# Moving attention rows by transfers in place of TensorE transposes in a two-layer attention and expert kernel

### What is the reference?

```python
q = (x @ q_w + q_b).reshape(B, N, H, hd).transpose(0, 2, 1, 3)
kv = (cond @ kv_w + kv_b).reshape(B, condN, 2, H, hd)
k = kv[:, :, 0].transpose(0, 2, 1, 3)
v = kv[:, :, 1].transpose(0, 2, 1, 3)
attn = jnp.einsum('bhnd,bhmd->bhnm', q * scale, k)
attn = jax.nn.softmax(attn, axis=-1)
out = jnp.einsum('bhnm,bhmd->bhnd', attn, v)
out = out.transpose(0, 2, 1, 3).reshape(B, N, C)
return out @ proj_w + proj_b
...
x = x + _L0_xattn_ref(_layernorm(x, axis=-1), ctx_768, ...)
x = x + _L0_ffn_ref(_layernorm(x, axis=-1), ...)
x = x + _L1_xattn_ref(_layernorm(x, axis=-1), ctx_768, ctx_768, ...)
x = x + _L1_ffn_ref(_layernorm(x, axis=-1), ...)
```

### What does the change do?

The transposes of the attention output are taken out, with the division on tokens and ScalarE's copies. After each unit SyncE moves the four rows of sums from `osb` to a tile of 128 partitions x 16 columns (`move_attn`), and the 4 x 16 output rows to their places in `oT`. VectorE inverts the 16 columns at `kt` 2 (`invert`). SyncE stores the inverses to DRAM (`store_sums`) and reads them back spread over 64 partitions (`spread_sums`). GpSimd multiplies `oT` by them once for every two units (`divide`), and the projection waits for that. The loads of the next block's query parts are split: the first two are issued at the end of unit `g` 1, the rest among the new transfers of unit `g` 2.

```diff
...
@@ -171,9 +172,9 @@
         rest = sb("rest_of_high_part", [P, 2, 512])
         osb = sb("attn_T", [P, 512])
         browT = osb[0:NBC, 2 * P:3 * P]
-        otok = sb("attn_tokens", [P, 4, C])
+        oden = sb("inverse_sums_spread", [P, 512])
+        dcol = sb("sums_in_columns", [P, 16])
         oT = sb("attn_normed_T", [P, NC, 512])
-        rden = sb("denominators", [P, 4, 4])
         mpart = sb("max_of_chunks", [P, 2, 16, 4])
         mwork = sb("max_work", [P, 2, 3, 16])
         mparts = sb("max_parts", [P, 2, 3 * 16], BF16)
...
@@ -408,11 +410,12 @@
                                  parts[:, part, :, :]).then_inc(s_jst, 16)
                 sp.wait_ge(s_jst, jst.next(48))
 
-            def stack_q(vb, apart=True):
+            def stack_q(vb, r0, r1, apart=True):
 
                 b = vb % QB
                 q0 = (vb & 1) * (H * 512)
-                for r, part in enumerate(QPART):
+                for r in range(r0, r1):
+                    part = QPART[r]
                     if apart and r > 0:
                         sp.wait_ge(s_qstack, 96 * vb + 16 * r)
                     sp.dma_start(Qs[HD * r:HD * (r + 1), q0:q0 + H * 512].rearrange("p (h q) -> p h q", h=H),
...
@@ -470,6 +473,34 @@
                 sp.wait_ge(s_xa, 2 * (QB + b) + 2)
                 sp.dma_start(out_dram[:, 4 * b:4 * b + 4, :], xs[:, 4 * b:4 * b + 4, :]).then_inc(s_xout, 16)
 
+            def move_attn(u):
+
+                vb, g = u // G, u % G
+                sp.wait_ge(s_osb, u + 1)
+                for j in range(4):
+                    sp.dma_start(dcol[32 * j:32 * (j + 1), :],
+                                 osb[32 * j + HD:32 * j + HD + 1, :].rearrange("a (n q) -> a n q", q=16)).then_inc(s_dcol, 16)
+                if g == 0 and vb > 0:
+                    sp.wait_ge(s_pj, 2 * vb)
+                p0 = g % 2 * 64
+                for j in range(4):
+                    sp.dma_start(oT[p0 + HD * j:p0 + HD * (j + 1), g // 2, :], osb[32 * j:32 * j + HD, :]).then_inc(s_omove, 16)
+
+            def store_sums(u):
+                sp.wait_ge(s_dinv, u + 1)
+                if u > 0:
+                    sp.wait_ge(s_omove, 80 * u + 64)
+                sp.dma_start(d_scr.rearrange("j (n q) -> (j n) q", q=16), dcol[:, :]).then_inc(s_dst, 16)
+
+            def spread_sums(u):
+
+                g = u % G
+                sp.wait_ge(s_dst, 16 * (u + 1))
+                if g % 2 == 0 and u > 0:
+                    sp.wait_ge(s_on, u // 2)
+                p0 = g % 2 * 64
+                sp.dma_start(oden[p0:p0 + 64, :], d_scr.unsqueeze(1).broadcast_to([4, HD, 512])).then_inc(s_omove, 16)
+
             def swap_k(u, old):
 
                 if old == 0:
@@ -481,8 +512,19 @@
             move_rows(0)
             for u in range(NU):
                 vb, g = u // G, u % G
-                if g == 2 and vb + 1 < NB:
-                    stack_q(vb + 1)
+                loads = g == 2 and vb + 1 < NB
+                if u > 0:
+                    move_attn(u - 1)
+                if loads:
+                    stack_q(vb + 1, 2, 3)
+                if u > 0:
+                    store_sums(u - 1)
+                if loads:
+                    stack_q(vb + 1, 3, 4)
+                if u > 0:
+                    spread_sums(u - 1)
+                if loads:
+                    stack_q(vb + 1, 4, 6)
                 if u == FIRST_SWAP:
                     swap_k(u, 0)
                 if g == 1 and vb == 4:
@@ -501,6 +543,8 @@
                         sp.dma_start(wq[:, :, :], L1_xattn_Wq.rearrange("(c p) n -> p c n", p=P)).then_inc(s_wq2, 16)
                 if u + 1 < NU:
                     move_rows(u + 1)
+                if g == 1 and vb + 1 < NB:
+                    stack_q(vb + 1, 0, 2)
                 if (vb, g) in KJOB and KJOB[vb, g][1] >= 6:
                     store_k1(KJOB[vb, g][0])
                 if FIRST_SWAP < u < FIRST_SWAP + G:
@@ -511,6 +555,9 @@
                 sp.dma_start(w2[slot], L1_ffn_W2[e].rearrange("(f p) c -> p f c", p=P)).then_inc(s_wex[slot], 16)
 
             sp.wait_ge(s_sc, 4 * KT * NU)
+            move_attn(NU - 1)
+            store_sums(NU - 1)
+            spread_sums(NU - 1)
             load_expert(0, 0)
             store_x(QB - 1)
             store_normed(QB - 1)
@@ -607,6 +654,12 @@
                     ins = pool.tensor_tensor(xs[:, 4 * b + t, :], xs[:, 4 * b + t, :], xn[:, t, :], ALU.add)
                 ins.then_inc(s_x2, 1)
 
+            def divide(u):
+
+                pool.wait_ge(s_omove, 80 * (u + 1))
+                c = u % G // 2
+                pool.tensor_tensor(oT[:, c, :], oT[:, c, :], oden[:, :], ALU.mult).then_inc(s_on, 1)
+
             z16 = zero[:, 0:1].broadcast_to([P, 16])
 
             def max_parts(u):
@@ -637,6 +690,8 @@
                 vb, g = u // G, u % G
                 if g == 0 and 2 <= vb <= QB + 1:
                     add_expert_bias(vb - 2)
+                if g % 2 == 0 and u > 0:
+                    divide(u - 1)
                 if g == 1 and vb + 1 < NB:
                     low_part()
                 if (vb, g) in KJOB and KJOB[vb, g][1] < 6:
@@ -650,6 +705,7 @@
                     add_bias(vb + 1)
                 if g == 1 and vb > 0:
                     norm("f", vb - 1)
+            divide(NU - 1)
             norm("f", NB - 1)
 
 
...
@@ -891,25 +947,9 @@
                                     start=(kt == 0), stop=(kt == KT - 1), tile_position=(0, 32 * j))
                 ins.then_inc(s_pv, 1)
 
-            osbT_seen = Count()
-
-            def turn_attn():
-                take_misc()
-                pe.wait_ge(s_osb, osbT_seen.next())
-                for t in range(4):
-                    ins = pe.transpose(ps[:, MISC, t * P:(t + 1) * P], osb[:, t * P:(t + 1) * P], ident[:, :])
-                ins.then_inc(s_oTmm, 1)
-                leave_misc(s_on, norm_seen)
-
-            def turn_back(c):
-                take_misc()
-                for t in range(4):
-                    ins = pe.transpose(ps[:, MISC, t * P:(t + 1) * P], otok[:, t, c * P:(c + 1) * P], ident[:, :])
-                ins.then_inc(s_o2, 1)
-                leave_misc(s_oT, oTc_seen)
-
             def project_out(vb, i):
                 take_misc()
+                pe.wait_ge(s_on, 2 * vb)
                 if vb == QB + 1 and i == 0:
                     pe.wait_ge(s_wo2, 16)
                 for t in range(2 * i, 2 * i + 2):
@@ -966,11 +1006,7 @@
                     score(vb, g, kt, 3)
                     items(4)
 
-                    if kt == 1 and u > 0:
-                        turn_attn()
                     if g == 0 and vb > 0:
-                        if kt in (4, 5):
-                            turn_back(kt - 4)
                         if kt in (6, 8):
                             project_out(vb, (kt - 6) // 2)
                     if g == 1 and vb + 1 < NB:
@@ -1031,9 +1067,6 @@
             for u in range(NU):
                 unit(u)
             weigh(NU - 1, KT - 1)
-            turn_attn()
-            turn_back(0)
-            turn_back(1)
             project_out(NB, 0)
             project_out(NB, 1)
             turn_tokens("f", NB - 1, 0)
@@ -1205,12 +1238,6 @@
                         act.wait_ge(s_pv, pv_free.now())
                 act.activation(probs[0:r, par, j, :], ps[0:r, SCB + bank_of(4 * kt + j)[0], :], ACT.Exp, scale=SCALE).then_inc(s_exp, 1)
 
-            o2 = Count()
-
-            def copy_attn_T(c):
-                act.wait_ge(s_o2, o2.next())
-                act.activation(oT[:, c, :], ps[:, MISC, :], ACT.Copy).then_inc(s_oT, 1)
-
             def unit(u):
                 vb, g = u // G, u % G
                 more = u + 1 < NU
@@ -1218,8 +1245,6 @@
                     par = (KT * u + kt) % 2
                     for j in range(2):
                         probabilities(kt, j, par)
-                    if g == 0 and vb > 0 and kt in (5, 6):
-                        copy_attn_T(kt - 5)
                     if g == 1 and vb + 1 < NB:
                         if kt in (3, 4):
                             copy_tokens_T(0, kt - 3)
@@ -1278,8 +1303,6 @@
             copy_rows(0)
             for u in range(NU):
                 unit(u)
-            copy_attn_T(0)
-            copy_attn_T(1)
             act.wait_ge(s_sg, QB - 1)
             act.activation(sg[:, 0:512 * (QB - 1)], sg[:, 0:512 * (QB - 1)], ACT.Sigmoid).then_inc(s_sig, 1)
             copy_tokens_T(1, 0)
@@ -1414,19 +1437,17 @@
                 dve.tensor_reduce(mwork[:, u % 2, 0, :], mpart[:, u % 2, :, :], AX.X, ALU.max).then_inc(s_mm, 1)
 
             pv_seen = Count()
-            oTmm = Count()
-
-            def copy_attn():
+
+            def copy_attn(u):
                 dve.wait_ge(s_pv, pv_seen.next(KT))
+                if u > 0:
+                    dve.wait_ge(s_dcol, 64 * u)
+                    dve.wait_ge(s_omove, 80 * u)
                 dve.tensor_copy(osb[:, :], ps[:, PVB, :]).then_inc(s_osb, 1)
 
```

(30 more changed lines are left out.)

### Where does the old version spend its time?

The page is one execution under the profiler, slowest core; times in us unless marked ns, Lnnn a source line. Parts: engine busy times, 40 slices in busy tenths (PEclk is TensorE's granted clock), DMA queues, the critical chain, the costliest instruction groups (busy, mean ns, idle before and its releaser), DMA issues.

```text
span 1751.4 us, 49490 instructions
## 1 busy us (share of the span) xinstructions
PE 1607.5 (92%) x21412; PEld 736.0 (42%) x21412; DVE 1250.0 (71%) x2768; ACT 1013.6 (58%) x1936; POOL 330.2 (19%) x625
## 2 busy tenths in 40 slices
PE   5699999999999999999999999999999952799997
PEld 2334344343434443444343434434443321466665
DVE  3298888888888888988888889898989317322211
ACT  3127777676777667766777677777767740122221
POOL 5002000220232014112201220032001010242432
PEclk8569999999999999999999999999999975799999
DMA  6940200020002002221210020002000022043531
GB/s 134 137 81 2 51 26 20 2 57 3 21 2 63 3 5 49 48 40 32 53 20 3 14 52 19 2 32 51 3 15 15 2 69 76 25 124 95 130 88 21
DMA packets 58898, 73.71 MB, mean 42 GB/s; under 512 B 8554, under 2 KB 51441, under 8 KB 58546
## 3 DMA queue, kind: packets, MB, share of 16 engines
q1 hardware_dynamic: 52536, 62.15, 15.4%
q0 software_dynamic: 6144, 8.39, 2.7%
HBM read 50.47 MB, written 19.66 MB: 40 GB/s over the span
## 4 chain that ended last, share of the span: by engine, by line
PE 82%; DVE 8%; ACT 3%; issue 3%; DMA 1%; POOL 1%; SPq 1%; POOLq 0%; DVEq 0%
PE ps L844 19%; PE ps L890 19%; PE ps L872 19%; PE ps L1102 6%; PE ps L1121 6%; PE ps L709 6%; DVE max_of_chunks L1408 5%; ACT probs_or_context L1206 3%; PE ps L729 1%; PE ps L750 1%; DMA query_stack<-max_rows 1%; PE ps L900 1%; SPq L427 1%; PE ps L907 1%; POOL x_normed L590 1%
## 5 line engine op out<-in xcount | busy, mean ns | idle before, releaser
L1408 DVE TENSOR_REDUCE max_of_chunks<-ps 128x1 f32<-128x401 f32 x2048 | 1047.5, 567 | 186.6 <-PE ps L844 172.3
L1206 ACT ACTIVATE probs_or_context<-ps 128x512 f32<-128x512 f32 (+1 forms) x1664 | 880.0, 597 | 369.3 <-PE ps L872 364.7
L844 PE MATMUL ps<-key_stack,query_stack 96*32 96x401 bf16 x8192 | 734.1, 344 | 24.7 <-issue 14.8
L872 PE MATMUL ps<-query_stack,key_stack 99*32 99x512 bf16 x6528 | 652.9, 382 | 15.1 <-ACT probs_or_context L1206 9.9
L890 PE MATMUL ps<-probs_or_context,values_and_ones 128*32 128x512 f32 (+1 forms) x3328 | 438.8, 599 | 0.9 <-ACT probs_or_context L1206 0.7
L844 PEld LDWEIGHTS ps<-key_stack,query_stack 96*32 96x32 bf16 x8192 | 227.4, 96 | 411.6 <-DVE max_of_chunks L1408 277.3
L872 PEld LDWEIGHTS ps<-query_stack,key_stack 99*32 99x32 bf16 x6528 | 186.0, 97 | 262.0 <-ACT probs_or_context L1206 102.6
L619 POOL TENSOR_TENSOR max_parts<-zero_column,max_work 128x16 bf16<-128x16 f32 x32 | 7.0, 218 | 861.0 <-DVE max_work L1414 861.0
L1102 PE MATMUL ps<-query_stack,key_stack 128*128 128x512 f32 x256 | 115.8, 607 | 0.7 <-ACT query_stack L1292 0.7
L1121 PE MATMUL ps<-key_stack 128*128 128x256 f32 x512 | 113.5, 380 | 0.0
L1297 ACT ACTIVATE key_stack<-ps,bias_columns 128x512 f32<-128x512 f32 x64 | 44.0, 687 | 119.0 <-PE ps L1102 119.0
(11 more groups left out here) (167 smaller groups left out, 797.5 us busy)
## 6 DMA issues: line engine op xcount, KB each, us to landing
key_stack<-in_L_ffn_W_dram SPq DMA_DIRECT2D x16, 1024.0 KB, 8.5
query_stack<-q_parts_scratch SPq DMA_DIRECT2D x48, 256.0 KB, 4.3
key_stack<-k_parts_scratch SPq DMA_DIRECT2D x48, 200.1 KB, 5.0
q_parts_scratch<-parts SPq DMA_DIRECT2D x24, 256.0 KB, 2.8
k_parts_scratch<-key_stack SPq DMA_DIRECT2D x2, 1200.8 KB, 11.2
k_parts_scratch<-parts SPq DMA_DIRECT2D x9, 256.0 KB, 3.0
out_dram<-x_resident SPq DMA_DIRECT2D x4, 512.0 KB, 3.1
normed_tokens_scratch<-x_normed SPq DMA_DIRECT2D x4, 512.0 KB, 4.2
```

The lines of the kernel that those rows point to most:

```text
L844: ins = pe.matmul(ps[c0:c0 + COLS, bank, 0:MC], Qs[0:MAXROW, q0 + c0:q0 + c0 + COLS], ks[0:MAXROW, h, m0:m0 + MC], start=True, stop=True, ...
L872: ins = pe.matmul(ps[c0:c1, SCB + bank, :], ks[0:ROWS, h, kt * P + c0:kt * P + c1], Qs[0:ROWS, q0:q0 + 512], start=True, stop=True, tile_p ...
L1206: act.activation(probs[0:r, par, j, :], ps[0:r, SCB + bank_of(4 * kt + j)[0], :], ACT.Exp, scale=SCALE).then_inc(s_exp, 1)
L1408: dve.tensor_reduce(mpart[:, u % 2, n // 4, n % 4:n % 4 + 1], ps[:, bank_of(n)[0], 0:MC], AX.X, ALU.max).then_inc(s_mx, 1)
```

### What were the times without the change?

| | before |
|---|---|
| median of 3 runs | 1748.39 (1744.99 to 1754.63) |
| profiled execution: time, span | 1753.15, 1751.4 |
| TensorE busy | 1607.5 (92%) |
| VectorE busy | 1250.0 (71%) |
| ScalarE busy | 1013.6 (58%) |
| GpSimd busy | 330.2 (19%) |
| 300 to 800 us of the span: TensorE, VectorE, ScalarE, GpSimd busy | 486.65, 438.02, 352.75, 95.39 of 500 |
| transposes of `attn_T` (L900), 128 | 21.4 busy |
| transposes of `attn_tokens` (L907), 64 | 11.4 busy |
| TensorE waiting at L750 for `attn_tokens` (L1427) | 7.0 in 7 waits |
| last copy of `attn_T` begins | 1416.75 |
| a row of maxima, issue to landing, least/median/most | 1.7/1.8/3.6 |

### What happened to the run time?

New time over old: 0.9957, so close to no change.

The changed kernel takes 1740.35 us, median of 17 runs (1736.56 to 1745.82), beside 1747.13 (1744.31 to 1754.63) for the kernel before on the same chips. The ratio is 0.9957, 95% interval 0.9945 to 0.9969: 0.43% faster, about 7.5 us (the two medians differ by 6.8).

The account below looks back on a forecast made before the run. TensorE was taken to bound the units, busy 486.65 of 500 us, with VectorE near behind. The terms -33 + 12 + 5 = -16 us gave 1732 us, 8 times in 10 between 1708 and 1756.

Parts of the forecast that it names:

- both places that pay: Three key swaps holding SyncE's queue, counted at 12 us, and the chain behind the last unit, 5 us more.
- three terms of the sum: -33 us in the units, +12 at the key swaps, +5 behind the last unit: -16 us.
- the price of the stops at the key swaps: SyncE held until about 750, sums 6 us late for VectorE, TensorE stopped: up to 18 us, counted as 12.
- The tail behind the last unit: From last copy to projection, 6.3 us before; the new chain takes about 12, so 5 us more.
- The gain in the units: Transposes and waiting for the division off TensorE's path: 39 us in all, counted as 33.
- The transposes' place on TensorE: Four transposes cost TensorE about 0.66 us; 32 turns and 16 turns back give 32 us.
- The waiting for the division: TensorE's waits at L750 for VectorE's division go away: 7.0 us, making 39 us in all.
- the discount: 39 us counted as 33, as VectorE's copy at `kt` 0 has no TensorE work behind it to catch up in.
- The hidden landing of the sums: Four transfers issue in 2.4 us, land 1.8 later, about 4.9 after the copy begins; the inversion's place is 6.9 after.
- the rival with 3 us of waiting in most units: Query loads delay the sums, VectorE waits 3 us or more: 1765 us; slower by over 0.5% was given 0.18.

### Why was the prediction wrong on the size?

The prediction was 1732 us, 16 us faster; measured are 1740.35 and a gain of 7.5 us. The direction and both places that pay were right, and three terms of the sum were too small. The step that failed is the price of the stops at the key swaps: 12 us in the sum, 21.6 measured. The tail behind the last unit, 5 in the sum and 8.3 measured, missed the same way. The gain in the units, 33 in the sum and 38 to 41 measured, missed the other way and hid part of it.

**Main cause of the measured outcome.** TensorE bounds the units, and freeing it of 192 transposes and of waiting for the division is worth 41.4 us there (the 31 intervals from one copy of the attention bank to the next, with the key swaps moved out of the way, beside the kernel before). Most of it is given back in two places. In three units SyncE's in-order queue holds the new transfers of the sums behind a key swap, VectorE stops at the inversion and TensorE behind it: 21.6 us. Behind the last unit the chain of transfers takes 8.3 us more than the transposes did. 41.4 - 21.6 - 8.3 = 11.5 us, less the 1.3 us by which the profiled execution started its units later, is all but 0.2 of the 10.5 us by which the profiled span fell. The medians fell by less, 6.8 us: the profiled execution of the kernel before was 6.0 us above its median. Its last two intervals took 3.9 us more than in the kernel before with only its key swaps moved, with a granted clock of 0.88 and 0.78 in two stretches where the other has 1.00. Beside that other trace the gain in the units is 37.8 us.

**The transposes' place on TensorE: right.** The prediction priced four transposes at 0.66 us from the timeline, 32 us for all 48 groups. The kernel before with nothing but the transposes left out has its 31 intervals between the copies of the attention bank 30.4 us shorter. Those hold 45 of the groups, or 0.68 us each; beside the other trace of the kernel before it is 26.8 us, or 0.60 each.

**The waiting for the division, and the discount: wrong.** 7.0 us of TensorE's waiting for VectorE's division were added, 39 us in all, and then 6 taken off, "since VectorE's copy at `kt` 0 then has no TensorE work behind it to catch up in". Hardly anything had to be taken off: with the key swaps out of the way the units are 41.4 us shorter, 37.8 beside the other trace. TensorE's waiting for VectorE's maxima is then 9.8 us in 18 waits, as before the change, so VectorE's copy holds it up no more than it did. Spare VectorE work of 0.36 us in each of the 32 units took back 1.9 us of the gain. VectorE's busy share of 88% beside TensorE's 97% is the likely reason, which no run tests by itself.

**The hidden landing of the sums: right, outside the swaps.** In most units the four transfers took 2.4 us to issue and the last landed about 1.7 later (the median of these transfers), ahead of the inversion's place. The query loads, split among them, did not delay it: the rival with 3 us of waiting in most units did not come. GpSimd's multiplication was in time for every projection but the last.

**The key swaps: the mechanism right, the size wrong.** The prediction read from the trace before that SyncE is held by a swap until about 750, in three units, and that VectorE then waits 6 us. It waited 6.1 us in the first of them. It then counted 12 us of 18, without a reason for the third that it left out, and put the clock behind the stops at nothing. Measured are 21.6: with the three swaps issued behind the sums, the three intervals fell from 47.85, 48.21 and 47.31 us to 40.38, 39.72 and 40.56, by 22.7 in all, the others rose by 1.1, and the kernel fell from 1740.35 to 1723.28 us. The same move in the kernel before changed nothing (ratio 1.0003). With the swaps in their place and the inversion three `kt` later in two of the three units, those two fell to 39.48 and 40.65 us and the third stayed at 48.32. So it is VectorE's wait, and neither the transfers' traffic nor the queue by itself.

TensorE stood for 5.48, 5.65 and 3.96 us, but the intervals lost 7.5, 8.5 and 6.8. The difference is seen in the granted clock. The stretches below are the stop in the first of the three units, the 5 us behind it, and the time after those (changed kernel; busy us of PE, PEld, DVE, ACT and POOL, granted clock, DMA share, GB/s):

```profile
733.00:739.00 6.00, 0.82 (x8) 0.00 (x0) 0.44 (x2) 0.68 (x2) 0.00 (x0) 0.91 0.52 86
739.00:744.00 5.00, 4.71 (x48) 2.05 (x52) 2.79 (x6) 1.20 (x2) 0.00 (x0) 0.50 0.13 30
744.00:760.00 16.00, 16.00 (x256) 6.08 (x252) 12.80 (x27) 9.49 (x19) 0.00 (x0) 0.98 0.01 4
```

TensorE came back from its 5.5 us at 0.50, that is 1.2 GHz, for about 5 us. Behind the other two stops it is 0.50 over 5 us as well (787.3 to 792.3 and 834.8 to 839.8). A group of 32 matmuls of the side work fell there. The first row is the changed kernel's; the second is the same group of the same unit in the kernel with the late inversion, which has no stop there and is granted 1.00 around it:

```profile
741.13 3.63 PE L765 MATMUL ps<-w_expert_gate,x_normed_T 128*32 128x256 f32 x32
```

```profile
734.18 1.91 PE L765 MATMUL ps<-w_expert_gate,x_normed_T 128*32 128x256 f32 x32
```

Some 5 us at half clock are 2.5 us of work lost. The three stops, 15.1 us, and three times 2.5 make 22.6, beside the 22.7 that the three intervals lost. The Trainium skill, "TensorE: Matmul & The Clock Gate", Part 1, "What's actually happening", says that the gate passes every clock pulse only while the array has been busy of late and halves the rate when it has stood idle; the row with 0.50 behind the stop agrees.

**The tail: right in kind, too small.** 5 us more were predicted, 8.3 measured: from the last copy to the projection 6.3 us before and 14.6 after. The predicted 12 us for the chain left out that the store of the inverses waits for the four transfers of output rows. With the sums sent first and without that wait the stretch was 12.1 us, and GpSimd waited last for the output rows. In the changed kernel the spread is the longest link: issued by 1407.34, and GpSimd starts at 1411.33, 4 us later.

### What carries over to other kernels?

A transfer that an engine waits for at a fixed place needs more than a short flight: it needs an issuing queue that is free at that time. Read the queue's own timeline for everything that holds it, and put bulk transfers behind the short ones that something waits for. Where one engine bounds and a second feeds it bank by bank, a stop of the second costs its own length and then the clock that the first has lost; a lighter load on the second brought at most 2 us here. Work taken off the bounding engine is worth its place there, and the end of the loop, where nothing covers the new chain, is to be priced by itself.

### What did the runs show of the hardware?

TensorE's stops of 5.5, 5.7 and 4.0 us were each followed by about 5 us at half clock. So landings that VectorE missed by 6.1, 6.3 and 5.0 us cost 7.5, 8.5 and 6.8 us. The Trainium skill, "DMA: Bandwidth & Descriptors", "Anatomy of one DMA — SWDGE (gpsimd) path", says that the DMA engines do not wait on semaphores and that a wait is made by the issuing sequencer ahead of the dispatch; the trace agrees for SyncE, which issued nothing but the swap's six transfers for 11.5 us while its waits held it. Four transfers of one row each to 32 partitions took SyncE 2.44 us to issue, 0.61 each, beside the 1.7 us that one of them takes to land. And a read of 8 KB from DRAM spread over 64 partitions (128 KB written) reached its reader 4 us after its issue, where the 8 KB store that wrote them took 1.4.
